# First attention loop of a four-layer graph network: item and unit numbers fetched a turn ahead into SBUF, lists and masks eight deep, bias rows stored a turn later

## What was changed

The numbers of a turn's items and units are loaded by two DMAs into SBUF (`turn_items`, `turn_units`) during the turn before, and SyncE reads them from there into registers in one block at the start of a turn. Turns 0 and 1 are written out ahead of the loop and still read the numbers from DRAM. `sources` and `slot` get eight places, one for each item of a turn; in the first attention a place is loaded again once the gathers (list) or VectorE (mask) of the same place one turn earlier are done. List and mask of an item share one semaphore. The first half of a unit's bias is stored after the sixth item's loads and not the fifth's; the second half is stored in the next turn, after the second item's loads, and not at the end of its own. In the weighted attentions only the counts that are waited for are written otherwise.

```diff
--- before.py
+++ after.py
@@ -120,8 +120,8 @@
         rows = sb("rows", [P, RING, RANKS, 256])
         prod = sb("prod", [P, RANKS, D])
         pv = sb("pv", [P, RING, RANKS, HEADS * (C + 2)])
-        slot = sb("slot", [P, RING, SLOT])
-        sources = sb("sources", [P, RING, RANKS])
+        slot = sb("slot", [P, UNIT, SLOT])
+        sources = sb("sources", [P, UNIT, RANKS])
         ident = sb("ident", [P, P])
         onesf = sb("onesf", [P, P])
         tile_row = sb("tile_row", [1, ITEMS], U8)
@@ -1416,10 +1416,25 @@
         edge_logged, bias_ready, unit_did = sem("edge_logged"), sem("bias_ready"), sem("unit_did")
         bias_stored = [sem(f"bias_stored{h}") for h in range(2)]
 
-        def load_unit(sp, u):
-
-            first = sp.value_load(unit_table[bass.ds(u, 1), 0:1], min_val=0, max_val=ITEMS - UNIT)
-            tile = sp.value_load(unit_table[bass.ds(u, 1), 1:2], min_val=0, max_val=DENSE)
+        item_in = sources_loaded + [sem(f"item_in{k}") for k in range(RING, UNIT)]
+        turn_in = sem("turn_in")
+        turn_items, turn_units = sb("turn_items", [1, UNIT, 2], I32), sb("turn_units", [1, 3, 4], I32)
+
+        def fetch_turn(sp, q):
+
+            sp.dma_start(turn_items[:, :, :], item_table[bass.ds(q * UNIT, UNIT), :].rearrange("(o i) k -> o i k", o=1)
+                         ).then_inc(turn_in, 16)
+            sp.dma_start(turn_units[:, :, :], unit_table[bass.ds(q - 2, 3), :].rearrange("(o i) k -> o i k", o=1)
+                         ).then_inc(turn_in, 16)
+
+        def unit_at(sp, u, row=None):
+
+            entry = unit_table[bass.ds(u, 1), :] if row is None else turn_units[:, row, :]
+            return (sp.value_load(entry[:, 0:1], min_val=0, max_val=ITEMS - UNIT),
+                    sp.value_load(entry[:, 1:2], min_val=0, max_val=DENSE))
+
+        def load_unit(sp, u, first, tile):
+
             sp.wait_ge(unit_spread, u + 1)
             sp.dma_start(unit_src[:, :, :], source_ranks[bass.ds(first, UNIT), :, :].rearrange("i p r -> p i r")
                          ).then_inc(unit_loaded, 16)
@@ -1427,9 +1442,8 @@
             sp.dma_start(unit_off[:, :], unit_table[bass.ds(u, 1), 2:3].rearrange("o k -> (o k)").partition_broadcast(P).bitcast(F32)
                          ).then_inc(unit_loaded, 16)
 
-        def store_bias(sp, after, h):
-
-            tile = sp.value_load(unit_table[bass.ds(after - 1, 1), 1:2], min_val=0, max_val=DENSE)
+        def store_bias(sp, after, h, tile):
+
             sp.wait_ge(bias_ready, after * 2 + (h + 1))
             rows_of = edge_bias[bass.ds(tile, 1), :, :].rearrange("o (g d) (t c) -> (o d t) g c", d=4, c=P)
             sp.dma_start(rows_of[:, h * HALF:(h + 1) * HALF, :],
@@ -1531,6 +1545,7 @@
 
             @block.sync
             def _(sp):
+                sp.sem_inc(turn_in, 32)
                 for h in range(2):
                     sp.sem_inc(bias_stored[h], 16)
 
@@ -1549,8 +1564,10 @@
             q_col = 2 * D
             PER = 2 if kind == "added" else 1
 
+            TURNS_MIN = E // (RANKS * P * UNIT)
+
             def turns_of(engine):
-                first = engine.value_load(counts[0:1, 4:5], min_val=2, max_val=ITEMS // UNIT - 1)
+                first = engine.value_load(counts[0:1, 4:5], min_val=TURNS_MIN, max_val=ITEMS // UNIT - 2)
                 if phase == 0:
                     return first, 0
                 n = engine.value_load(counts[0:1, 0:1], min_val=2, max_val=ITEMS // RING - 2)
@@ -1566,36 +1583,62 @@
                         for dst, src in loads:
                             params_in.did(sp.dma_start(dst, src), 16)
 
-                    def load_item(q, k):
-                        j, quad = k % RING, (q * PER + k // RING)
-                        if kind == "added":
-                            at = sp.value_load(item_table[bass.ds(quad * RING + j, 1), 0:1], min_val=0, max_val=ITEMS - 1)
-                        else:
-                            at = quad * RING + j
-                        item = slots[bass.ds(at, 1), :, :].rearrange("o p k -> p (o k)")
-
+                    def load_item(quad, j):
+
+                        item = slots[bass.ds(quad * RING + j, 1), :, :].rearrange("o p k -> p (o k)")
                         sp.wait_ge(step_did, (before + quad) * (RING * STEPS) + (phase * STEPS + j * STEPS + 2))
-                        sp.dma_start(sources[:, j, :], source_ranks[bass.ds(at, 1), :, :].rearrange("o p k -> p (o k)").bitcast(F32)
-                                     ).then_inc(sources_loaded[j], 16)
-
+                        sp.dma_start(sources[:, j, :], source_ranks[bass.ds(quad * RING + j, 1), :, :].rearrange(
+                            "o p k -> p (o k)").bitcast(F32)).then_inc(sources_loaded[j], 16)
                         sp.wait_ge(ring_free, (before + quad) * RING + (j + 1))
                         sp.dma_start(slot[:, j, RANKS:3 * RANKS], item[:, RANKS:3 * RANKS]).then_inc(slot_loaded[j], 16)
 
+                    def load_place(q, k, item):
+
+                        quad, j = q * PER + k // RING, k % RING
+                        if not (isinstance(q, int) and q == 0):
+                            sp.wait_ge(rows_gathered[j], (quad - 1) * (16 * RANKS))
+                        sp.dma_start(sources[:, k, :], source_ranks[bass.ds(item, 1), :, :].rearrange("o p k -> p (o k)").bitcast(F32)
+                                     ).then_inc(item_in[k], 16)
+                        if not (isinstance(q, int) and q == 0):
+                            sp.wait_ge(ring_free, (quad - 1) * RING + (j + 1))
+                        sp.dma_start(slot[:, k, RANKS:3 * RANKS],
+                                     slots[bass.ds(item, 1), :, RANKS:3 * RANKS].rearrange("o p k -> p (o k)")
+                                     ).then_inc(item_in[k], 16)
+
                     if kind == "added":
-                        for k in range(RING * PER):
-                            load_item(0, k)
+                        def item_at(q, k):
+                            return sp.value_load(item_table[bass.ds(q * UNIT + k, 1), 0:1], min_val=0, max_val=ITEMS - 1)
+
+                        for k in range(UNIT):
+                            load_place(0, k, item_at(0, k))
                             if k == RING - 1:
-                                load_unit(sp, 0)
+                                load_unit(sp, 0, *unit_at(sp, 0))
                                 load_params()
-                        with sp.Fori(1, n) as q:
-                            load_unit(sp, q)
-                            for k in range(RING * PER):
-                                load_item(q, k)
-                                if k == RING:
-                                    store_bias(sp, q, 0)
-                            store_bias(sp, q, 1)
+                        load_unit(sp, 1, *unit_at(sp, 1))
+                        for k in range(UNIT):
+                            load_place(1, k, item_at(1, k))
+                            if k == 5:
+                                store_bias(sp, 1, 0, unit_at(sp, 0)[1])
+                        fetch_turn(sp, 2)
+                        with sp.Fori(2, n) as q:
+                            sp.wait_ge(turn_in, q * 32)
+                            sp.sem_inc(sync_go, 1)
+                            items = [sp.value_load(turn_items[:, k, 0:1], min_val=0, max_val=ITEMS - 1) for k in range(UNIT)]
+                            units = [unit_at(sp, None, row) for row in range(3)]
+                            fetch_turn(sp, q + 1)
+                            load_unit(sp, q, *units[2])
+                            for k in range(UNIT):
+                                load_place(q, k, items[k])
+                                if k == 1:
+                                    store_bias(sp, q - 1, 1, units[0][1])
+                                if k == 5:
+                                    store_bias(sp, q, 0, units[1][1])
+                        store_bias(sp, n - 1, 1, unit_at(sp, n - 2)[1])
+                        tile = unit_at(sp, n - 1)[1]
                         for h in range(2):
-                            store_bias(sp, n, h)
+                            store_bias(sp, n, h, tile)
+                        sp.wait_ge(turn_in, n * 32)
+                        sp.sem_inc(sync_go, 1)
                         for h in range(2):
                             sp.wait_ge(bias_stored[h], n * 16 + 16)
                             sp.sem_inc(sync_go, 1)
@@ -1615,14 +1658,17 @@
                         for k in range(RING * PER):
                             j, quad = k % RING, q * PER + k // RING
 
-                            pool.wait_ge(sources_loaded[j], (before + quad) * 16 + 16)
+                            if kind == "added":
+                                pool.wait_ge(item_in[k], q * 32 + 32)
+                            else:
+                                pool.wait_ge(sources_loaded[j], (before + quad) * 16 + 16)
 
```

(20 more changed lines are left out.)

## The program it belongs to

```python
src = concat([edge_index[0], arange(n)]); dst = concat([edge_index[1], arange(n)])
h = (x @ W).reshape(n, 4, 32)
e = leaky_relu(sum(h * att_src, -1)[src] + sum(h * att_dst, -1)[dst], 0.2)
p = exp(e - segment_max(e, dst)[dst])
alpha = p / (segment_sum(p, dst)[dst] + 1e-16)
out = segment_sum(alpha[:, :, None] * h[src], dst)     # then bias, residual, layer norm
```

## Baseline

| | us |
|---|---|
| time, median of 3 runs (lowest, highest) | 5074.05 (5073.27, 5077.95) |
| profiled execution, its own time | 5089.15 |
| profiled execution, span | 5087.4 |
| busy VectorE (share) | 3391.7 (67%) |
| busy GpSimd (share) | 2771.7 (54%) |
| busy TensorE (share) | 1999.6 (39%) |
| busy ScalarE (share) | 1328.3 (26%) |
| gathers of all three attentions (L1623), 1344 | 1300.8, 968 ns each |
| idle GpSimd before them | 960.5, of it 561.5 for lists |
| of that, before the first gather at 1420.78 | 143.97 |
| first list and last bias store of the first attention issued | 1418.27 and 2140.1 |

### Its profile

How to read it: one execution, slowest core, us unless ns; L and a number is a source line. 1 busy time by engine, 2 the same in 40 slices (tenths; PEclk the granted TensorE clock), 3 DMA queues, 4 the chain that set the end, 5 groups by cost and what they waited for, 6 DMA issues and landing times. The chain is left out here.

```text
span 5087.4 us, 72473 instructions
## 1 busy us (share of the span) xinstructions
PE 1999.6 (39%) x10841; PEld 1645.1 (32%) x10841; DVE 3391.7 (67%) x12441; ACT 1328.3 (26%) x3455; POOL 2771.7 (54%) x2864
## 2 busy tenths in 40 slices
PE   1000000000034343334444344443488697786883
PEld 0000000000023333223333223333367476575673
DVE  6651888888867676766666666666566566565664
ACT  1210111111223332211111001111155365464562
POOL 1475665655056565417777247776067175373672
PEclk9999999999955555565555565555699798897996
DMA  1011333343033333313333133333166364463661
GB/s 38 21 10 36 46 45 44 44 45 44 3 77 78 74 78 73 69 48 104 105 105 104 31 96 105 105 105 87 39 193 165 86 189 114 140 188 69 184 176 39
DMA packets 458064, 432.55 MB, mean 85 GB/s; under 512 B 285152, under 2 KB 362745, under 8 KB 457376
## 3 DMA queue, kind: packets, MB, share of 16 engines
q0 software_dynamic: 117728, 289.15, 24.4%
q1 hardware_dynamic: 340162, 141.76, 11.5%
HBM read 377.66 MB, written 52.93 MB: 85 GB/s over the span
## 5 line engine op out<-in xcount | busy, mean ns | idle before, releaser
L1623 POOL DMA_INDIRECT rows<-table,sources x1344 | 1300.8, 968 | 960.5 <-DMA sources<-source_ranks 561.5
L1671 PE MATMUL ps<-pv,ident 128*128 128x136 f32 (+1 forms) x2688 | 713.1, 445 | 1157.1 <-DVE pv L1766 1156.4
L2162 POOL DMA_INDIRECT rows<-table,sources x768 | 737.3, 960 | 699.5 <-DMA sources<-source_ranks 476.8
L1671 PEld LDWEIGHTS ps<-pv,ident 128*128 128x128 f32 x2688 | 608.9, 324 | 1256.7 <-DVE pv L1766 1256.7
L1087 POOL DMA_INDIRECT stage<-table,slot x520 | 505.4, 972 | 329.9 <-DMA slot<-slots 167.2
L903 PE MATMUL ps<-ident,htile 128*128 128x128 f32 x250 | 50.5, 350 | 1376.8 <-ACT htile L878 1366.7
L903 PEld LDWEIGHTS ps<-ident,htile 128*128 128x128 f32 x250 | 38.7, 182 | 1386.6 <-ACT htile L878 1369.4
L1636 ACT ACTIVATE pv<-dif 128x16 f32<-128x16 f32 x336 | 77.9, 232 | 1508.0 <-DVE dif L1754 1507.8
L1732 DVE TENSOR_TENSOR prod<-rows,stage 128x512 f32<-128x512 f32 x224 | 155.1, 692 | 362.8 <-issue 248.1
L2183 PE MATMUL ps<-stage,query_now 128*128 128x400 f32 x768 | 306.8, 527 | 84.8 <-ACT query_now L2276 84.7
L2359 DVE TENSOR_TENSOR prod<-rows,stage 128x512 f32<-128x512 f32 x192 | 133.0, 693 | 185.8 <-issue 140.1
(11 more groups left out here) (484 smaller groups left out, 5623.2 us busy)
## 6 DMA issues: line engine op xcount, KB each, us to landing
x_all<-edge_bias SPq DMA_DIRECT2D x192, 400.0 KB
rows<-table,sources POOLq DMA_INDIRECT x2112, 2.8
edge_bias<-stage SPq DMA_DIRECT2D x28, 800.0 KB
table<-stage SPq DMA_DIRECT2D x150, 128.0 KB
sources<-source_ranks SPq DMA_DIRECT2D x528, 2.0 KB, 1.8
stage<-table,slot POOLq DMA_INDIRECT x520
slot<-slots SPq DMA_DIRECT2D x336, 4.0 KB
slot<-slots SPq DMA_DIRECT2D x192, 2.0 KB
```

Of the source, the lines that this page charges most:

```text
L1623: G.indirect_dma_start(out=rows[:, j, r, 0:table.shape[1]], out_offset=None, in_=table, in_offset=bass.IndirectOffsetOnAxis(ap=sources[:, ...
L1671: mm = nc.tensor.matmul(ps[:, j % 2, 0:W], ident[:, :], pv[:, j, r, 0:W], start=(r == 0), stop=(r == RANKS - 1))
L2162: G.indirect_dma_start(out=rows[:, j, r, 0:table.shape[1]], out_offset=None, in_=table, in_offset=bass.IndirectOffsetOnAxis(ap=sources[:, ...
```

## Timing with the edit

The kernel now needs 2.3% less time.

The changed kernel takes 4960.9 us (4 runs, 4959.89 to 4961.89) where the kernel before, timed beside it, takes 5073.66 us (4 runs): a ratio of 0.9772, 95% interval 0.976 to 0.9783, or 112.8 us less. The profiled execution took 4959.89 us, with a span of 4958.1 us.

A forecast was written before the change was run, and what follows sets the result against it. The prediction took GpSimd to pace the first attention loop, running dry once a turn behind SyncE's second bias store and number fetches. Taking 116 of 128 us of list waits gave 5074 - 116 = 4958 us, range 4935 to 5000.

The forecast's parts named there:

- Where the time lay: First attention loop: GpSimd's waits for lists, 128 us inside the loop, about 10 in each of 13 turns.
- What removes it: First attention loop: numbers in SBUF a turn early, lists eight items ahead, second store out of the way remove nearly all 128 us.
- eight number fetches a turn: SyncE in the first attention loop: 2.76 us from slot issue to next list issue; eight per turn cost more than its transfers.
- What is left: First attention loop: GpSimd itself, about 40 to 41 us a turn; VectorE almost the same bound at 41, so some gain returns as waits.
- the forecast of 116: Whole kernel: 116 of the 128 us of list waits in the first attention loop go, 5074 - 116 = 4958 us.
- both of its terms: First attention loop: nearly all of 128 us of list waits removed, some gain returning as GpSimd waiting for VectorE; 116 us net.
- The way to a slower kernel: 14 number loads ahead of a turn's lists, 2.4 us each, make SyncE the bound: about 54 us a turn, near 5110 us; slower 0.04.

## Looking back

### Why the prediction was right

**The main cause is the place of the second bias store in SyncE's order.** SyncE issues everything in program order, and it stands at a store until VectorE has finished that half. With the store at the end of a turn, the next turn's numbers and lists could only follow it, and GpSimd ran dry: in the trace of the kernel before, 12 waits of 9.8 to 11.0 us for the first list of a turn, 122.4 us in all. Moving that store behind the next turn's second item, and nothing else, shortened the kernel before from 5080.3 to 5000.7 us and its loop by 82.2 us of the full change's 118.1. The full change with only this store put back took 5143.7 us, 63 us more than the kernel before, and its 12 waits were of 14.7 to 18.3 us.

It is the place and not the waiting that counts. SyncE's waits for VectorE at the stores (total us, times, longest us) are longer after the change than before:

```profile
SPq L1435 <- DVE stage L1500: 147.1, 28, 13.3
```

```profile
SPq L1449 <- DVE stage L1514: 195.6, 21, 20.5
```

They cost GpSimd next to nothing in the changed kernel, because the lists that it needs meanwhile have been issued ahead of the store.

**Where the time lay: right.** The prediction read 128 us of waits for lists inside the loop, about 10 us in each of 13 turns, and showed one of them as a chain from the store at 1805.55 us to the gather at 1817.58. The trace has 12 such gaps, not 13; the sum is right. After the change 6.3 us of waits for lists and masks are left, 121.4 less. In the trace the loop lost 118.1 us from its first to its last score instruction, and the timed kernel lost 112.8 of 5073.7 us; the prediction was 116.

**What removes it: right as a sum, not split.** The prediction put the gain down to three things at once: numbers in SBUF, lists eight items ahead, and the store out of the way. They do not weigh the same. With the store moved, lists eight deep were worth 22.3 us of the loop (597.2 with four deep, 574.9 with eight) and numbers in SBUF 13.3 us (588.2 with numbers from DRAM). Without the store's move the two together lost 63 us. The prediction also said that eight number fetches a turn cost SyncE more than its transfers. That is not what bounded the loop: with every number fetched from DRAM again the changed kernel took 4974.9 us, 14 more than with them in SBUF.

**What is left: right.** GpSimd was expected to pace the loop at 40 to 41 us a turn. In the changed kernel the first fetch of a turn is issued at 1491.18 us in turn 2 and at 1944.11 us in turn 13, 41.2 us a turn, just above that. Of 128 us the prediction left 12, mostly for new waits of GpSimd for VectorE. These rose from 1.2 us before (POOL rows L1623 <- DVE pv L1766, 4 times) to 10.9 us in 19 places, with each gather's own 0.30 us in both. Waits for lists and masks down by 121.4 us and waits for VectorE up by 9.7 make 111.7 us; 112.8 were measured, 118.1 by the traces of the loop. So the forecast of 116 was not right by luck: both of its terms show in the trace at about their size.

**The way to a slower kernel: its mechanism is real, its size was not.** The prediction feared the block of 14 number reads ahead of a turn's lists, at the 2.4 us of a fetch from DRAM, which would have made SyncE the bound. A fetch in the loop from DRAM is two register loads, of the table's address and of the value; a read from SBUF is one short one (register loads of SyncE, kernel before, then the changed kernel: count, ns min/median/max, first and last start us):

```profile
L1572 SPq TENSOR_LOAD <-item_table x112: 462/637/904, 1417.2 to 2099.8; - x112
...
L1572 SPq TENSOR_LOAD <-item_table_ptr x104: 1026/1051/1360, 1453.6 to 2098.6; - x104
```

```profile
L1626 SPq TENSOR_LOAD <-turn_items x96: 263/268/456, 1482.8 to 1940.0; - x96
```

The whole block takes 8.0 us (1728.2 to 1736.2 us in one turn), 0.57 us a number with its checks, not 2.4. It is hidden only because GpSimd has lists in hand while it runs. With the store put back ahead of it, the same block became part of the gap: from store to gather one turn took 17.46 us, where the kernel before, which fetched only the numbers of the unit and of the first item there, took 12.03. The Trainium skill, "DMA: Bandwidth & Descriptors", section "Latency and other measured facts", gives about 600 ns as the floor of such a register load. This trace is near that for the value from DRAM (637 ns median), but 462 ns at least from DRAM and 268 ns from SBUF lie below it, so here it is no floor.

**What stays open.** The changed kernel was not timed beside the experiments, and the 13.3 us for numbers in SBUF rest on one trace's loop each; in the timed runs the ratios' intervals overlap (0.976 to 0.9783 and 0.9775 to 0.9808). The run with lists four items ahead also held the masks back, so the two are not told apart. Neither SBUF numbers nor eight places were tried alone on the kernel before, nor was the first store's move from the fifth to the sixth item. Reading a turn's numbers ahead of the waiting store, with the store left at the end of its turn, was not tried either; so it is not measured how much of the 12 us from store to gather the number fetches behind the store make (three fetches and three transfers lie between the store at 1805.55 us and the next list at 1815.14).

### What to carry to other kernels

When an engine runs dry once a turn, look in the issuing queue's order for what stands ahead of its transfer, and for a wait there that has nothing to do with it; moving that one instruction behind the next turn's first loads gave 82 of 118 us here, with no new buffer. A long wait in that queue is no fault in itself: SyncE waits more at its stores after the change than before. Deeper buffers and cheaper bookkeeping paid only after that here: behind the same store the two together made the kernel 63 us slower, and the trace shows the block that reads a whole turn's numbers at once inside the gap. The same page of the Trainium skill, "DMA: Bandwidth & Descriptors", section "Rules for kernel authors", advises to issue a transfer early and wait late. Here the waits for lists and masks fell from 127.7 to 6.3 us with the loads free to go out ahead of the store, and rose to 186.9 us with the same loads held behind it.

### What the runs showed of the hardware

- The issue behind a bias store is slow. A store of 800 KB is itself issued in 0.34 us, and the next list's issue then takes 3.22 us where others take 0.33 (changed kernel; 2.98 to 3.30 us behind the eight stores from 1599.88 to 1742.57 us):

```profile
1742.57 0.34 SPq L1449 DMA_DIRECT2D edge_bias<-stage  x1
1743.10 3.22 SPq L1600 DMA_DIRECT2D sources<-source_ranks  x1
```

  In the kernel with numbers from DRAM, where a fetch stands between the two, the next issue takes 0.75 us and the one after 1.30:

```profile
1707.56 0.36 SPq L1449 DMA_DIRECT2D edge_bias<-stage  x1
1710.33 0.75 SPq L1600 DMA_DIRECT2D sources<-source_ranks  x1
1711.35 1.30 SPq L1604 DMA_DIRECT2D slot<-slots  x1
```

- Register loads behind such a store are slowed too. In the kernel with the store put back to the end of its turn, the longest read of a number from SBUF takes 1372 ns, against 456 in the changed kernel, and in one turn, behind a store issued at 1723.88 us, the eight item reads fill 6.9 us (1724.8 to 1731.7) in place of 4.6 (1728.2 to 1732.8 in the changed kernel):

```profile
L1627 SPq TENSOR_LOAD <-turn_items x96: 264/270/1372, 1503.7 to 2123.7; - x96
```

Why is not shown by these runs. Both would fit a store that keeps SyncE's queue busy for about 3 us after its issue; that is a guess.
